# Another order at the beginning of a two-layer diffusion transformer block, and pair sums by head

## The diff under test

The stage's steps are put in another order. Silu moves from 8 rows of 512 to 128 partitions of 32 columns: the condition is transposed first, and its vector steps stand behind the context's statistics. Four weight pieces are requested ahead of the biases, and modulation 0 moves from the context's transposes into the key products. The modulation of the context moves from 32 scalar activations to 8 vector operations. Key stores get a fourth slot. More of layer 0's steps run inside the preparation, and its last values run between layer 0's first queries. Two memsets of layer 0's key stacks stand earlier. In self-attention the sum of two tiles of exponentials is made head by head, and counted so. Layer 0 starts two of the next stage's steps one step later.

```diff
+def slowly(rounds, generator):
+    for _ in generator:
+        for _ in range(rounds):
+            yield
...
         s.begin()
         s.statistics()
-        yield from braid(s.turn(0), after(1 + TT, s.parts(0)), after(2, splits(1, 0, G)), after(2, modulations(0)))
-        yield from braid(s.keys(0), splits(1, G, G), s.turn(1), after(1, modulations(1)))
-        yield from braid(s.values(0), modulations(2, 3), after(1, s.modulate()), some(10, following))
-        yield from braid(s.parts(1), some(13, following), after(4, splits(0, 0, 2 * G)))
-        yield from s.keys(1)
-        yield from braid(some(1, following), s.values(1))
+        s.silu()
+        yield from braid(s.turn(0), after(1 + TT, s.parts(0)), after(1 + TT, splits(1, 0, G)), after(1 + TT, s.bias()))
+        yield from braid(s.keys(0), splits(1, G, G), s.turn(1), after(1, modulations(0, 1)), some(10, following))
+        yield from braid(s.values(0), modulations(2), modulations(3), after(1, s.modulate()), after(3, some(4, following)))
+        yield from braid(s.parts(1), some(9, following), splits(0, 0, G))
+        yield from braid(s.keys(1), splits(0, G, G))
+        values = s.values(1)
+        yield from braid(some(1, following), some(3, values))
+        yield from braid(some(11, following), after(2, slowly(4, values)))
...
# SyncE, begin: weights of AHEAD + 1 pieces before the biases
+            for p in range(Weights.AHEAD + 1):
+                self.w.stage(e, sp, p)
             for name, n in BIAS_COLS:
...
-            for p in range(Weights.AHEAD):
-                self.w.stage(e, sp, p)
...
# key slots
-            return self.kst[w % 3], self.k_stored[j](w - 3)
-        return self.kst[w % 3], self.k_stored[0]((6, 7, 5)[w]) if j else None
+            return self.kst[w % 4], self.k_stored[j](w - 4)
+        return self.kst[w % 4], self.k_stored[0](w + 4) if j else None
...
# VectorE
+        def silu():
             dve.wait_ge(*self.exped(0))
             e.tensor_scalar(self.silu[:], self.silu[:], 1.0, None, ALU.add)...
             e.reciprocal(self.silu[:], self.silu[:])...
-            e.tensor_tensor(self.silu[:], self.cond[:], self.silu[:], ALU.mult)...
-            dve.wait_ge(*self.cond_turned(0))
-            e.tensor_copy(self.cond_T[:, :, 0:B], k.bank[:, self.chains.of["cond"], 0:KC * B]...)
+            e.tensor_tensor(self.cond_T[:, :, 0:B], k.bank[:, self.chains.of["cond"], 0:KC * B]..., self.silu[:]..., ALU.mult)
...
+        def modulate():
+            dve.wait_ge(*self.mod_made(1))
+            dve.wait_ge(*self.t_wide(4 * KC - 1))
+            for c in range(KC):
+                x = self.xT[1][:, c, :].rearrange("p (b s) -> p b s", s=S)
+                scale, shift = (k.mod_col[:, i, c, :].unsqueeze(2).broadcast_to([P, B, S]) for i in (2, 3))
+                e.tensor_tensor(x, x, scale, ALU.mult).then_inc(self.modulated.sem, 1)
+                dve.wait_ge(*self.modulated(2 * c))
+                e.tensor_tensor(x, x, shift, ALU.add).then_inc(self.modulated.sem, 1)
+                yield
...
# ScalarE
-            for c in range(KC):
-                for b in range(B):
-                    e.activation(self.xT[1][:, c, b * S:(b + 1) * S], self.xT[1][:, c, b * S:(b + 1) * S], ACT.Identity,
-                                 bias=k.mod_col[:, 3, c, b:b + 1], scale=k.mod_col[:, 2, c, b:b + 1])...
...
# TensorE: the last values' banks
+    def value_ring(self, j):
+        return self.late_results if j else self.results    # banks 0 and 1 for j = 1, 0 to 3 before
...
# CrossAttention
-        self.norm = Norm(..., (k.ring(*first_turns), self.pairs), 2)
+        self.norm = Norm(..., (k.ring(*first_turns), self.pairs), 1 + layer)
...
         for n in range(2):
             yield from braid(s.query(n), quarter(n))
+            if not self.layer:
+                s.ones(n)
...
# SelfAttention, GpSimd
-            e.tensor_tensor(self.p[kt - 1][:], self.p[kt - 1][:], self.p[kt][:], ALU.add).then_inc(self.paired.sem, 1)
+            for h in range(GH):
+                e.tensor_tensor(self.p[kt - 1][:, h, :], self.p[kt - 1][:, h, :], self.p[kt][:, h, :],
+                                ALU.add).then_inc(self.paired.sem, 1)
# TensorE
-                pe.wait_ge(*self.paired(2 * n + j))
...
                 for h in range(GH):
+                    if paired:
+                        pe.wait_ge(*self.paired((2 * n + j) * GH + h))
                     mm = e.matmul(k.bank[h * HD:(h + 1) * HD, bk, :], k.ones[:], self.p[kt][:, h, :], ...)
# ScalarE
-                    act.wait_ge(*self.paired(2 * (n - 1) + kt // 2))
+                    act.wait_ge(*self.paired((2 * (n - 1) + kt // 2) * GH + GH - 1))
...
-        l0 = CrossAttention(k, w, "L0", 0, (1, 4, 4, 1, 4, 0), 6, ...)
+        l0 = CrossAttention(k, w, "L0", 0, (1, 4, 4, 1, 2, 2), 6, ...)
```

More of the change, by code:

```diff
@@ L413 @@
     begin: object = nothing
+    silu: object = nothing
+    bias: object = idle(1)
     modulation: object = idle(3)
@@ L449, in __init__ @@
         self.k_hi, self.k_lo = c("scalar_ctx_keys_hi", 4 * G), c("vector_ctx_keys_lo", 4 * G)
-        self.k_stored = [k.slots(f"ctx_keys_stored_{q}", 3, 2 * G) for q in ("pool", "sync")]
+        self.k_stored = [k.slots(f"ctx_keys_stored_{q}", 4, 2 * G) for q in ("pool", "sync")]
         self.vp, self.v_added = c("tensor_ctx_values", 2 * TT), c("vector_ctx_values", 2 * TT)
         self.v_stored = [k.slots(f"ctx_values_stored_{q}", 2, TT) for q in ("pool", "sync")]
-        self.results, self.chains = k.ring(0, 1, 2, 3), k.ring(6, 7)
+        self.results, self.late_results, self.chains = k.ring(0, 1, 2, 3), k.ring(0, 1), k.ring(6, 7)
         self.place()
@@ L463, in place @@
         self.bv = [at(f"prepare_value_bias{l}", [P, D], o) for l, o in enumerate((s_at(30), A_AT + 30 * KB))]
-        self.cond, self.silu = at("prepare_cond_rows", [B, D], A_TURNED), at("prepare_silu_rows", [B, D], A_ROWS)
+        self.cond, self.silu = at("prepare_cond_rows", [B, D], A_TURNED), at("prepare_silu_columns", [P, KC * B], A_ROWS)
         self.stats, self.mean_var = at("prepare_stats", [P, TT, 6], A_WIDE), at("prepare_mean_var", [P, TT, 2], A_WIDE + 128)
         self.rstd = at("prepare_rstd", [P, TT], A_WIDE + 192)
-        self.kst = [at(f"prepare_key_parts{i}", [P, 2, HALF], s_at(80) + 9856 + i * 8 * HALF, F32R) for i in range(3)]
+        self.kst = [at(f"prepare_key_parts{i}", [P, 2, HALF], s_at(80) + 9856 + i * 8 * HALF, F32R) for i in range(4)]
         small = OUTS + 10 * KB
@@ L512, in all_stored @@
         j = 1 - l
-        return [self.k_stored[j](w) for w in (5, 6, 7)], [self.v_stored[j](t) for t in (3, 4)]
+        return [self.k_stored[j](w) for w in (4, 5, 6, 7)], [self.v_stored[j](t) for t in (3, 4)]
     def run(self, s, following):
@@ L574, in modulation, with split @@
                 yield
+        def split(p):
+            if p:
+                self.w.stage(e, sp, p + Weights.AHEAD)
         def keys(j):
@@ L580, in values @@
             yield from self.store_values(e, sp, j) if j else idle(TT)()
-        return PrepareSteps(begin, modulation, split=lambda p: self.w.stage(e, sp, p + Weights.AHEAD), keys=keys, values=values)
+        return PrepareSteps(begin, modulation=modulation, split=split, keys=keys, values=values)
     def store_keys(self, e, q, j):
@@ L652, in begin @@
             dve.wait_ge(*self.silu_steps(1))
-            e.tensor_tensor(self.silu[:], self.cond[:], self.silu[:], ALU.mult).then_inc(self.silu_steps.sem, 1)
-            dve.wait_ge(*self.cond_turned(0))
             dve.wait_ge(*self.zeroed(0))
-            e.tensor_copy(self.cond_T[:, :, 0:B], k.bank[:, self.chains.of["cond"], 0:KC * B].rearrange(
-                "p (c b) -> p c b", b=B)).then_inc(self.condT_copied.sem, 1)
+            e.tensor_tensor(self.cond_T[:, :, 0:B], k.bank[:, self.chains.of["cond"], 0:KC * B].rearrange(
+                "p (c b) -> p c b", b=B), self.silu[:].rearrange("p (c b) -> p c b", b=B), ALU.mult).then_inc(self.condT_copied.sem, 1)
         def modulation(i):
@@ L731, in values @@
                     dve.wait_ge(*before)
-                e.tensor_tensor(tile[0:n, :], k.bank[0:n, self.results.of["value", i], :], self.bv[l][0:n, :],
+                e.tensor_tensor(tile[0:n, :], k.bank[0:n, self.value_ring(j).of["value", i], :], self.bv[l][0:n, :],
                                 ALU.add).then_inc(self.v_added.sem, 1)
                 yield
-        return PrepareSteps(begin, modulation, split=lambda p: self.w.split_lo(e, dve, p), statistics=statistics,
-                            turn=turn, parts=parts, keys=keys, values=values)
+        return PrepareSteps(begin, silu, modulation=modulation, split=lambda p: self.w.split_lo(e, dve, p), statistics=statistics,
+                            turn=turn, modulate=modulate, parts=parts, keys=keys, values=values)
+    def value_ring(self, j):
+        return self.late_results if j else self.results
     def mod_ring(self, i):
@@ L746, in begin, with bias @@
```

(35 more changed lines are left out.)

24 lines of the change are left out of this document (9 added, 15 removed).

## What the kernel has to compute

```python
def L0(x_q, x_kv, t_vec, ...):
    xq  = _ada_ln(x_q,  t_vec, Wss_q,  bss_q)     # (1 + scale) * ln(x) + shift, both from silu(t_vec) @ Wss + bss
    xkv = _ada_ln(x_kv, t_vec, Wss_kv, bss_kv)
    q, kv = xq @ Wq + bq, xkv @ Wkv + bkv
    ...                                           # softmax attention, 16 heads
    return x_q + (out @ Wp + bp)

def L1(x, c, context, ...):
    shift_a, scale_a, gate_a, shift_m, scale_m, gate_m = split(silu(c) @ W_mod + b_mod, 6)
    qkv = modulate(_ln(x), shift_a, scale_a) @ W_qkv + b_qkv
    ...                                           # self-attention
    x = x + gate_a[:, None] * attn_out
    q_c, kv_c = _ln(x) @ W_qc + b_qc, _ln(context) @ W_kvc + b_kvc
    ...                                           # cross-attention
    x = x + c_attn_out
    h = gelu(modulate(_ln(x), shift_m, scale_m) @ W_mlp1 + b_mlp1) @ W_mlp2 + b_mlp2
    return x + gate_m[:, None] * h
```

## Baseline

| | value |
|---|---|
| median of 3 runs | 2537.11 us |
| the profiled execution's own time | 2532.49 us |
| its span | 2530.7 us |
| TensorE matmuls busy | 2389.8 us, 94% |
| VectorE busy | 1393.1 us, 55% |
| ScalarE busy | 1025.3 us, 41% |
| GpSimd busy | 580.2 us, 23% |
| granted TensorE clock, mean | 0.983 |

### Its profile

How to read it: one execution, slowest core, us unless ns; L and a number is a source line. 1 busy time by engine, 2 the same in 40 slices (tenths; PEclk the granted TensorE clock), 3 DMA queues, 4 the chain that set the end, 5 groups by cost and what they waited for, 6 DMA issues and landing times.

```text
span 2530.7 us, 32358 instructions
## 1 busy us (share of the span) xinstructions
PE 2389.8 (94%) x12056; PEld 1675.6 (66%) x12056; DVE 1393.1 (55%) x2463; ACT 1025.3 (41%) x1831; POOL 580.2 (23%) x324
## 2 busy tenths in 40 slices
PE   6879999899999899999998899999999999999999
PEld 5656666578776344444444566666688888888887
DVE  4566666744565877777777566666642222232221
ACT  3454454423323555555554343444442332233232
POOL 2101111200000466666665311121111001101100
PEclk9899999999999899999999999999999999999999
DMA  6687787564664455656553497777431101110110
GB/s 211 192 214 221 213 222 217 165 209 176 208 206 149 106 133 129 157 134 157 131 139 89 125 237 184 204 212 202 155 88 59 59 1 59 59 58 1 59 42 17
DMA packets 261323, 354.19 MB, mean 140 GB/s; under 512 B 61027, under 2 KB 109243, under 8 KB 261166
## 3 DMA queue, kind: packets, MB, share of 16 engines
q1 hardware_dynamic: 259998, 348.27, 48.9%
q0 software_dynamic: 1168, 3.85, 0.4%
HBM read 233.78 MB, written 116.69 MB: 138 GB/s over the span
## 4 chain that ended last, share of the span: by engine, by line
PE 78%; DVE 7%; DMA 6%; ACT 3%; issue 3%; SPq 2%; POOL 0%; ACTq 0%; DVEq 0%; POOLq 0%
PE banks L396 40%; PE banks L2213 14%; PE banks L1913 6%; PE banks L1935 4%; PE banks L1892 4%; PE banks L1953 2%; DMA norm_x<-x 2%; PE banks L354 2%; PE banks L1322 2%; PE banks L1336 2%; PE banks L1343 2%; DVE negated_max L1827 1%; DVE negated_max L1221 1%; DVE norm_stats L312 1%; DMA norm_x<-in_x 1%
## 5 line engine op out<-in xcount | busy, mean ns | idle before, releaser
L1997 ACT ACTIVATE self_exponentials<-banks 128x512 f32<-128x512 f32 x512 | 286.3, 595 | 280.0 <-PE banks L1953 136.2
L1827 DVE TENSOR_REDUCE negated_max<-banks 128x1 f32<-128x512 f32 x512 | 330.7, 677 | 95.9 <-PE banks L1892 94.4
L2213 PE MATMUL banks<-mlp_w_down_hi,out_parts 128*128 128x512 f32 x1024 | 333.8, 389 | 0.1
L1793 POOL TENSOR_TENSOR self_exponentials<-self_exponentials,self_exponentials 128x2048 f32<-128x2048 f32 x63 | 289.7, 4599 | 187.9 <-ACT self_exponentials L1997 187.9
L337 POOL TENSOR_SCALAR norm_rstd<-norm_mean_var 128x4 f32<-128x4 f32 x32 | 8.0, 250 | 1341.6 <-DVE norm_mean_var L316 1341.6
L2170 DVE TENSOR_TENSOR out_parts<-wide,out_parts 128x512 fp32r<-128x512 f32 x128 | 92.0, 719 | 371.7 <-ACT out_parts L2242 371.7
L2232 ACT ACTIVATE wide<-banks,bias_columns 128x512 f32<-128x512 f32 x128 | 88.3, 690 | 426.0 <-PE banks L396 426.0
L1913 PE MATMUL banks<-self_query_stack,self_key_stack 98*128 98x512 f32 x512 | 232.9, 458 | 9.7 <-ACT self_exponentials L1997 6.8
L1913 PEld LDWEIGHTS banks<-self_query_stack,self_key_stack 98*128 98x128 f32 x512 | 97.2, 191 | 190.6 <-ACT self_exponentials L1997 155.8
L2213 PEld LDWEIGHTS banks<-mlp_w_down_hi,out_parts 128*128 128x128 f32 x1024 | 192.2, 188 | 40.5 <-DVE cross_last_x_rows L1265 0.5
L1892 PE MATMUL banks<-self_key_stack,self_query_stack 96*128 96x512 f32 x512 | 208.2, 410 | 9.0 <-DVE negated_max L1827 6.7
(11 more groups left out here) (208 smaller groups left out, 5339.5 us busy)
## 6 DMA issues: line engine op xcount, KB each, us to landing
L_query_stack<-q_parts_L SPq DMA_DIRECT2D x96, 256.0 KB, 4.9
norm_x<-x SPq DMA_DIRECT2D x24, 1024.0 KB, 7.9
self_query_stack<-q_parts_self SPq DMA_DIRECT2D x96, 256.0 KB, 4.1
self_key_stack<-k_parts_self SPq DMA_DIRECT2D x96, 256.0 KB, 6.4
cross_query_stack<-q_parts_cross SPq DMA_DIRECT2D x96, 256.0 KB, 4.8
x_rows<-x SPq DMA_DIRECT2D x23, 1024.0 KB, 6.1
x<-x_rows SPq DMA_DIRECT2D x22, 1024.0 KB, 5.0
q_parts_L<-out_parts SPq DMA_DIRECT2D x32, 512.0 KB, 4.9
```

The source lines that it names most:

```text
L1793: e.tensor_tensor(self.p[kt - 1][:], self.p[kt - 1][:], self.p[kt][:], ALU.add).then_inc(self.paired.sem, 1)
L1827: e.tensor_reduce(k.nm[n % 2][:, h * NT + t:h * NT + t + 1], k.bank[:, self.max_banks.of["max", i], :], AX_X, ALU.max, negate=True).then_i ...
L1997: e.activation(self.p[kt][:, h, :], k.bank[:, self.scores.of["score", i], :], ACT.Exp, scale=SCALE).then_inc(self.exp.sem, 1)
L2213: mm = e.matmul(bank, l, w, start=j == 0 and q == 0, stop=j == JC - 1 and q == 2)
```

## Expected

TensorE bounds the kernel, but not where the change acts: 44.9 us idle in the first 160. Gains of 5, 4, 4, 3 and 1 sum to 17 us off 2537.1: 2520 us, 8 times in 10 between 2507 and 2535.

## Timing with the edit

New time over old: 0.9898, so faster.

| | before | after |
|---|---|---|
| median | 2534.57 us (4 runs) | 2508.63 us (4 runs, 2504.1 to 2512.6) |
| ratio, 95% interval | | 0.9898 [0.9877, 0.9919] |
| profiled execution: own time, span | 2532.49, 2530.7 us | 2510.24, 2508.5 us |
| TensorE busy | 2389.8 us | 2386.9 us |
| GpSimd busy | 580.2 us | 611.2 us |

A forecast was written before the change was run, and what follows sets the result against it.

The forecast's parts named there:

- the step on self-attention: Self-attention's pair add cut in four: GpSimd is idle 188 us before, TensorE not seen waiting for it; counted nothing either way.
- The front: Start of the kernel: statistics read first, silu in short columns, modulation product moved out; 5 of 14.0 us gained.
- Key stage: Key products: four store slots and a normalisation not queued behind waiting stores remove the 3.0 us wait and more: 4 us.
- First normalisation: Before layer 0's queries: 5.3 us norm_x wait shrinks through earlier steps and 8 vector operations replacing 32 scalar activations: 4 us.
- First queries: Layer 0's first queries: 7.2 us of waits for maxima partly filled by last context values, memsets issued early: 3 us.
- The clock: TensorE's granted clock, mean 0.90 in the first 160 us: one more us gained.
- the feared 36 us: Self-attention: 0.58 us more for each of 63 adds lands on the path; kernel ends at 2556 despite the 17 gained.

## Review

### Why the prediction was right in direction and range, and which of its steps missed

The forecast was 2520 us, 17 us faster, with 2507 to 2535 as its range and 0.62 for faster; the kernel took 2508.6 us, 25.9 us faster. The likeliest time was 11 us too high. The main reason is the step on self-attention, which counted nothing for what was worth 9.5 us: with that one part of the change taken back the kernel took 2518.1 us, 16.9 us less than the kernel before beside it. So the rest of the sum, which was to bring 17 us, came out right, but partly by luck: of its parts one was about right, one too small, one named the wrong wait, and one put a gain on something that brought none.

The main cause is two parts of the change. One is the place of the normalisation of the first x batch, whose steps moved from the context's value products into its key products: with these steps put back among the value products the kernel took 2520.3 us and not 2508.6. The other is the cut of self-attention's pair add (the sum of two tiles of exponentials, made by GpSimd) into four: with the add in one piece again it took 2518.1 us, 9.5 more. The two parts alone in the kernel before took 2513.1 us, 23.9 us below that kernel.

The first query product of layer 0 starts 13.9 us sooner (78.9 and 65.0 us), and three steps from kernel to kernel add up to it. The early normalisation in the kernel before brings 7.0 us (71.9). The context's modulation on VectorE, together with the fourth key slot, the last values between the queries and the memsets moved forward, brings 3.1 us more (68.8). The new front brings the last 3.8 us (65.0).

**The front, forecast 5 us: sound.** The step said that reading the context's statistics ahead of a short silu, and the modulation product out of the front, let the transposes start sooner, and that the weight splits give some back. The first context transpose moved from 21.4 to 15.4 us. With the front as before and all else as changed the first query product came 3.8 us later and the kernel took 2512.1 us, 3.5 more by the medians, though the intervals overlap.

**Key stage, forecast 4 us: the wrong wait.** The step was to take away TensorE's 3.0 us wait for a key part, and a little beside it, by four store slots in place of three and a normalisation no longer queued behind waiting stores. In the kernel before, that wait ended at 96.2 us, at layer 0's first keys. VectorE was not idle ahead of these key parts, as it would be if it waited for a slot; it was busy with a statistic, a weight split and the aggregates of the next normalisation. A wait for a slot stands elsewhere, in layer 1's keys, where ScalarE waits for a store:

```profile
95.26 0.37 DVE L316 BATCH_NORM_AGGREGATE norm_mean_var<-norm_stats 128x2 f32<-128x6 f32 x4
95.55 1.40 DVE L719 SCALAR_TENSOR_TENSOR prepare_key_parts<-banks,bias_columns,prepare_key_parts 128x308 fp32r<-128x308 f32 x3
...
41.35 0.52 ACT L894 ACTIVATE prepare_key_parts<-banks,bias_columns 128x308 fp32r<-128x308 f32 x1 [3.92 <-DMA k_parts_ctx<-prepare_key_parts]
```

The wait that was named is not gone: TensorE now waits 3.7 us for key parts, in two pieces. What did go is a wait of 2.9 us for the normalised context rows, queued behind the key part that waited for its slot. But with four slots and the old front it is still 2.4 us, so the slot is not shown to have removed it. The fourth slot by itself was not tried.

**First normalisation, forecast 4 us: right mechanism, too small.** The step took the 5.3 us wait for norm_x for the whole delay and had the wait shrink because the steps start sooner and 32 small ScalarE activations become 8 VectorE operations. But in the kernel before TensorE was idle for 8.0 us between the last context value and the first query product, and the granted clock of that stretch was 0.59, with transposes of 417 to 477 ns. Now it is idle for 1.6 us at a clock of 1.00, and the same transposes take a median of 273 ns in place of 421. The earlier start is the larger part. The statistics ran from 57.7 to 67.3 us before and run from 32.6 to 38.6 now; they had been held by their place in VectorE's queue, each behind the copy of a value bank that TensorE had first to fill. The steps moved ahead are worth 7.0 us at the first query product by themselves in the kernel before, and 12.7 us where they are taken back from the changed kernel. The 12.7 us are too much, since there the load of x was also issued later (49.8 us, in the kernel before 37.5) and the statistics stood behind VectorE's own modulation. The modulation's move counts for less, part of the 3.1 us above: on ScalarE, 2.85 us of it stand between two x tiles that the first query product needs.

**First queries, forecast 3 us: missed.** The last context values between the queries were to fill the waits for maxima. With these values in one run again the kernel took 2505.2 us, interval of the ratio 0.9832 to 0.9907 against the change's 0.9877 to 0.9919, and the last exponential of layer 0 started at 480.9 us in place of 480.6. A wait of 3.9 us ahead of the first score and one of 3.2 us for maxima remain in the changed kernel. Ahead of that score, at 131.0 us, the last loads of stacked keys and of row maxima landed at 130.8 and 130.7 us, so the score most likely waited for these, and values placed between the queries don't bring them sooner; the profile names no releaser for this wait.

**The clock, forecast 1 us: not to be told apart.** The mean granted clock of the first 160 us rose from 0.90 to 0.93. No run separates what this gave.

**Self-attention, forecast nothing: the step that failed.** It argued that GpSimd has slack (188 us idle ahead of the adds) and that TensorE is not seen waiting for it. Both are true, and the cut costs GpSimd 30 us (252 adds of 1299 ns for 63 of 4599) that no one waits for, so the feared 36 us did not come either. But GpSimd was on the path through VectorE. Four operations of VectorE on SBUF tiles, three weight splits and one row normalisation, took 4.45 to 4.77 us where their like take 0.53 to 0.7. Each began within 0.7 us behind the start of a pair add of 4.5 to 4.6 us and ended 0.3 to 0.6 us behind its end. The maxima behind them in the queue came late, and TensorE waited 2.6, 2.6 and 4.6 us for maxima. With adds of 1.3 us the same four operations took 1.17 to 1.54 us. With the add whole again they were 4.45 to 4.77 us again, the waits for maxima were 13.0 us in place of 6.0, and the stage took 600.7 us in place of 592.8. That TensorE may begin the sums of the first head sooner is no part of it: with four adds and one wait for all of them the stage took 589.2 us and the kernel 2502.4.

This is the rule that the Trainium skill has in "SBUF — State Buffer", section "Who interferes with whom": VectorE and GpSimd contend for a shared pair of ports which one holds for its whole instruction, a `tensor_tensor` with both inputs in SBUF and a `tensor_scalar` in a 2-port mode among the operations that need it, while `tensor_reduce` never does on trn2. The traces agree: both kinds were held to 4.45 to 4.77 us, and the reductions beside an add, which read the banks, took at most 0.69 us. The traces show no port and no mode, only who was held and how long.

### What to carry to other kernels

An engine whose work nobody waits for can still lengthen another engine's operations: compare an operation's longest case with its median, and lay the long ones beside the other engine's timeline. If VectorE shares a stage with GpSimd, try GpSimd's long SBUF operations in pieces: here 4.6 us cut into pieces of 1.3 paid, though it took 10% more GpSimd time. Where an early chain feeds the next stage, put its steps in the in-order queue ahead of copies that TensorE paces, and see that its load goes out early too. Before a wait is put down to a lack of buffers, look whether the engine that it waits for stood idle ahead of it. More work put into a gap ahead of a DMA round trip bought nothing here.

### What was not expected of the hardware

One instruction of VectorE took 4.77 us in place of 0.53 with no wait shown in the profile, as busy time: self-attention had 453.2 us of VectorE before and 440.9 after, for the same operations. So the busy time of an engine does not count its waits for semaphores, but it does count the time for which another engine holds it up, 12.3 us more here before than after.

Short GpSimd operations can hold VectorE for long too, when they follow one another. In the kernel with the first normalisation put back among the value products, four GpSimd operations of about 1.3 us (x_rows) ran back to back in self-attention, and one VectorE operation lasted through all four. GpSimd, then VectorE, then TensorE:

```profile
1327.98 4.98 POOL L1809 TENSOR_TENSOR x_rows<-x_rows,self_gate_and_bias 128x512 f32<-128x512 f32 x4
1328.40 5.10 DVE L1888 TENSOR_TENSOR heads_float<-heads_float,sums_turned 128x512 f32<-128x512 f32 x1
1334.25 0.76 PE L1927 MATMUL banks<-self_key_stack,self_query_stack 96*128 96x512 f32 x1 [4.04 <-DVE negated_max L1862]
```

In the other traces the same operation got in behind the first of the four (1.0 to 1.7 us in the kernel before). What decides this is not shown. So cutting an operation shortens the usual hold and gives no bound on the longest.

The traces of one stage differ by some microseconds between kernels whose instructions there are the same. From the first self-attention product's bias step to the first exponential of self-attention, 308.0 us passed in the changed kernel's trace (488.0 to 796.0) and 303.3 us (488.3 to 791.6) in that with whole adds. Marks within a trace are therefore good to about 5 us over a long stretch, and the 22.2 us between the two spans understate the 25.9 us of the medians.
